# Scans of a state-space block: reordered copies on ScalarE, later skip products, and four lower bounds issued early

## The chip, the cores and the metric

The kernel runs on one Trainium2 chip, the same program on all 8 cores. Each core computes 2 of the 16 batches and nothing passes between cores. The metric is the device time of the slowest core in microseconds (us).

## What is computed

Two layers, each added to its input. Per batch: 128 tokens, 128 features.

```python
# layer 0: four steps of attention over a graph with typed edges
for t in range(4):
    k, q, v = lin(concat(x, ctx, pl * pc))          # v, k scaled by a command vector
    e = leaky(edge score by type); prob = softmax(e)
    x_ctx = lin(concat(ctx, prob @ v))               # "context" of the next step
x = x + lin(concat(x, x_ctx))
# layer 1: convolution, norm, and a clipped scan over time
xr, gate = split(x @ W_in.T); xn = norm(silu(conv(xr + cond)))       # 256 columns
Bm, Cm, dt = split(xn @ W_xproj.T, 3)                                 # 16 states each
h = clip(h * Ad + Bd * xn, -10, 10)      for each time, 16 states x 256 columns
y = einsum(C, h) + D * xn
x = x + (y * silu(gate)) @ W_out.T
```

## The kernel before

Everything is written out by hand: one instruction stream per engine, each carried out in its own order, held together by semaphores. The attention comes first: 8 slots `n` (4 steps by 2 batches `b`), in which TensorE runs `rows_and_values(n)`, `turn(n - 1)` (a transpose of the probabilities PR), `scores(n)`, `context(n - 1)`, `values(n)`. Inside `rows_and_values(n)`, `kept_context(n - 1)` puts one product (two in the last step, n - 1 >= 6) of the old context into a PSUM bank that `context(n - 1)` adds to; it stands between the second and the third of the score rows, which waits for PP from VectorE (`joint`).

Then the scan layer. The 2 x 256 x 16 recurrences of a core are cut into 16 units `u` of 512 (UNITS, 8 per batch); a unit is four groups of 128 recurrences. The state is carried as a running sum held between two bounds that move with time. Per unit:

- E(u), the outer product of XN and BT, 128 x 512: `outer_dve` on VectorE for units 0, 9, 10, `outer_pool` on GpSimd for 1 to 4, 8, 11, and `outer_states` on ScalarE for the rest;
- `upper(u)` on TensorE: four running sums (TRI times E) and the upper bound (BITS times Y) into one PSUM bank; ScalarE copies the bank to HI (its own `upper(u)`); `lower(u)` on TensorE then adds the lower bound to the same bank;
- `scan(u)` on VectorE: four clipped scans, PSUM and HI to V;
- `weigh(u)` on GpSimd: V times CR, back into HI (unit 15 on VectorE);
- `collect(u)` on TensorE: four small products (HI times a selection) that add into the y of the batch half.

`upper(u)` and `lower(u - 1)` alternate on TensorE, and a table `side` hangs other steps behind a unit. Two of these are of interest. `skip_part(b)` begins the y of batch b with XD(b) (XN reordered, times D), which GpSimd makes: `reorder` writes XQ in two copies, `skip` multiplies them. `add_linear(b)` adds MT(b) times XQ(b). `collect` may only add to a y that `skip_part` has begun. On VectorE `gate` makes Z from a finished y, `project_out` multiplies it by W_out, and `result` writes OUT. GpSimd's queue, SP's queue and the others have no planner; the order is the order of the code. SP's queue is idle in the scans and nothing is moved on it.

The steps that the prediction speaks of are in the functions below, under the names used here; `scan_bank(u)` (L278) gives units four PSUM banks in turn, and `outer` and `weighted` (L282, L287) are shared by VectorE and GpSimd.

Of the kernel before, what the change touches and what calls it, by code (L numbers as in the profile page):

```python
# [18 lines left out]
ACT = mybir.ActivationFunctionType  # L19
# [29 lines left out]
MAGIC = 1597463007.0  # L49
ROOT_STEPS = 3  # L50
NV = 6
WARM = (8, 6, 2, 1, 4, 4)
ACT_RUNS = ((5, 8), (12, 16))
NBANKS = 4
# [29 lines left out]
def build_program(nc, xT, adj, w128, mask, rows, ind, bits, small, w16, out):  # L84
    with ExitStack() as ctx:
# [226 lines left out]
        def _(pe):  # L312
# [80 lines left out]
            def value_part(n, c):  # L393
                x = mm(bank[U_BANK[n % B]][:, VP], w("wv", c * D, (c + 1) * D), parts(n)[c], c == 1, c == 2)
                if c == 2:
                    x.then_inc(s["v_product"], 1)
# [73 lines left out]
            def rows_and_values(n):  # L470
                if n > 0:
                    third_part(n)
                else:
                    pe.wait_ge(s["arep_ready"], 2)
                if n == 1:
                    pe.wait_ge(s["arep_b1_ready"], 2)
                if n < B:
                    score_rows(n, 0)
                score_rows(n, 1)
                if n >= B:  # L480
                    kept_context(n - 1)
                pe.wait_ge(s["pp_ready"], n + 1)
                score_rows(n, 2).then_inc(s["rows_product"], 1)
                value_part(n, 1)
                value_part(n, 2)

            def entity_rows():

# [141 lines left out]
            def project_out(b, c):  # L630
# [3 lines left out]
                if c == OC - 1:  # L634
# [28 lines left out]
            side = {0: lambda: turn_convolved(1), 1: lambda: (project(1), rows_of_bc(0)), 2: lambda: (weights_everywhere(0), linear_part(0)),  # L663
                    3: lambda: turn_decay(1), 4: lambda: turn_products(1), 5: lambda: (skip_part(0), add_linear(0)),
                    7: lambda: (rows_of_bc(1), collects(0, 3)),
                    8: lambda: (weights_everywhere(1), linear_part(1), collect(3)), 9: lambda: (skip_part(1), add_linear(1)),
                    11: lambda: collects(4, 8), 13: lambda: [project_out(0, c) for c in range(OC)], 14: lambda: collects(8, 11), 15: lambda: collect(11)}
            for u in range(UNITS):
                upper(u)
                if u >= 1:  # L670
                    lower(u - 1)
                if u in side:
                    side[u]()
            lower(UNITS - 1)
            collects(12, UNITS - 1)
            project_out(B - 1, 0)
# [4 lines left out]
        def _(v):  # L681
# [345 lines left out]
            for u in range(UPB + 1, UNITS):  # L1027
                scan(u)
                if u == UPB + 3:
                    gate(0, 1)  # L1030
                if u == UNITS - 2:
                    result(0)
                    gate(B - 1, 0)
            v.wait_ge(s["v_ready"], UNITS)
# [6 lines left out]
        def _(act):  # L1041
# [107 lines left out]
            def keep_weights(b):  # L1149
                act.wait_ge(s["cr_product"], b + 1)  # L1150
                a_(CR[:, b, :], bank[6 + b][:, 256:256 + S], ACT.Copy).then_inc(s["cr_ready"], 1)

            def upper(u):
                act.wait_ge(s["hi_product"], u + 1)
                a_(HI[:, u, :], scan_bank(u), ACT.Copy).then_inc(s["hi_ready"], 1)
# [32 lines left out]
            squares(1)  # L1188
            upper(3)
            outer_states(0, 12, 4)  # L1190
            first_part(1)
            upper(4)
            second_part(1)
# [5 lines left out]
            upper(7)  # L1199
            keep_rows(1)  # L1200
            outer_states(1, 4, 2)
            upper(8)
            keep_weights(1)
            outer_states(1, 6, 3)
# [7 lines left out]
        @block.gpsimd  # L1212
        def _(pool):
            tt, ts = nc.gpsimd.tensor_tensor, nc.gpsimd.tensor_scalar
            for i, x in enumerate((1.0, 1.0, -1.0, -0.5, 0.5)):
                x = nc.gpsimd.memset(consts[:, i:i + 1], x)
            x.then_inc(s["consts_ready"], 1)
            nc.gpsimd.memset(zero[:], 0.0).then_inc(s["zeroed"], 1)
            nc.gpsimd.memset(X1[:, :, 0:PAD], 0.0).then_inc(s["x1_padded"], 1)
            nc.gpsimd.memset(Y3[:], 0.0).then_inc(s["y3_blank"], 1)  # L1220
            pool.wait_ge(s["bits_loaded"], 16)
            nc.gpsimd.tensor_copy(IDENT[:], ident_bf).then_inc(s["ident_ready"], 1)  # L1222
            pool.wait_ge(s["row_bias_kept"], 1)
            pool.wait_ge(s["pick_ready"], 1)
            for t in range(1, T_ITER):
                ts(left_bias[:, B * t:B * (t + 1)], row_bias[:, B * t:B * (t + 1)], pick[:, 2 * t:2 * t + 1], pick[:, 2 * t + 1:2 * t + 2],
                   ALU.mult, ALU.add).then_inc(s["step_bias_ready"], 1)
                ts(right_bias[:, B * t:B * (t + 1)], row_bias[:, B * t:B * (t + 1)], pick[:, 2 * t + 1:2 * t + 2], pick[:, 2 * t:2 * t + 1],
                   ALU.mult, ALU.add).then_inc(s["step_bias_ready"], 1)
            pool.wait_ge(s["step_bias_ready"], 2 * (T_ITER - 1))  # L1230
            pool.wait_ge(s["pkpv_ready"], 2)
            pool.wait_ge(s["pv_bias_ready"], 1)
            pool.wait_ge(s["xvals_kept"], 1)
            for n in range(B, SLOTS):
                t, b = n // B, n % B
                ts(VXB[:, n, :], XVALS[:, b, :], pv[:, n:n + 1], pvb[:, n:n + 1], ALU.mult, ALU.add).then_inc(s["xvals_ready"], 1)
                pool.wait_ge(s["xrows_kept"], 1)
                ts(XRB[:, n, :], XROWS[:, b, :], pick[:, 2 * t + 1:2 * t + 2], right_bias[:, n:n + 1], ALU.mult, ALU.add).then_inc(s["xsides_ready"], 1)
                ts(XLB[:, n, :], XROWS[:, b, :], pick[:, 2 * t:2 * t + 1], left_bias[:, n:n + 1], ALU.mult, ALU.add).then_inc(s["xsides_ready"], 1)
            pool.wait_ge(s["alog_tanh"], 1)  # L1240
            ts(nA[:, 1, :], nA[:, 0, :], -0.01, None, ALU.mult).then_inc(s["na_ready"], 1)
            pool.wait_ge(s["small_loaded"], 16)
            tt(TE[:], cond_rows, conv_rows.rearrange("p (o c) -> p o c", o=1).broadcast_to((TAPS + 1, B, DI)), ALU.mult).then_inc(s["te_ready"], 1)
            pool.wait_ge(s["rows_loaded"], 16)
            pool.wait_ge(s["w7_loaded"], 16)
            for k in range(TAPS):
                tt(WIN4[:, k, :], w("winx"), row("conv", k * DI, (k + 1) * DI), ALU.mult).then_inc(s["win4_ready"], 1)
            def reorder(b, c):

                pool.wait_ge(s["xn_ready"], b + 1)  # L1250
                nc.gpsimd.tensor_copy(XQ[:, b, c * P:(c + 1) * P].rearrange("p (g j q) -> p j g q", j=GU, q=CG),  # L1251
                                      XN[:, b, c * P:(c + 1) * P].rearrange("p (j g q) -> p j g q", j=GU, q=CG)).then_inc(s["xq_ready"], 1)

            def skip(b):

                pool.wait_ge(s["xq_ready"], OC * (b + 1))
                tt(XD[:, b, :], XQ[:, b, :], row("dskip"), ALU.mult).then_inc(s["xd_ready"], 1)  # L1257

            def norm_root(b):

                pool.wait_ge(s["variance_ready"], b + 1)
                tt(root[:, 0, b:b + 1], root_of[:, 0, b:b + 1], consts[:, 3:4], ALU.pow).then_inc(s["norm_root"], 1)  # L1262

            def cap_root(b):

                pool.wait_ge(s["squares_summed"], b + 1)
                ts(root_of[:, 1, b:b + 1], ssq[:, b:b + 1], 1.0, None, ALU.min).then_inc(s["square_capped"], 1)
                pool.wait_ge(s["square_capped"], b + 1)
                tt(root[:, 1, b:b + 1], root_of[:, 1, b:b + 1], consts[:, 4:5], ALU.pow).then_inc(s["cap_root"], 1)

            pool.wait_ge(s["consts_ready"], 1)
            norm_root(0)
            cap_root(0)
            def outer_pool(u):

                pool.wait_ge(s["bt_ready"], u // UPB + 1)
                pool.wait_ge(s["xn_ready"], u // UPB + 1)
                outer(nc.gpsimd, u).then_inc(s["e_pool_ready"], 1)

            def weigh(u):  # L1280

                pool.wait_ge(s["cr_ready"], u // UPB + 1)
                pool.wait_ge(s["v_ready"], u + 1)
                weighted(nc.gpsimd, u).then_inc(s["q_ready"], 1)

            pool.wait_ge(s["rest_ready"], 1)
            outer_pool(1)
            outer_pool(2)
            norm_root(1)
            outer_pool(3)  # L1290
            outer_pool(4)
            for c in range(OC):
                reorder(0, c)
            skip(0)
            weigh(0)
            cap_root(1)
            weigh(1)
            weigh(2)
            outer_pool(8)
            weigh(3)  # L1300
            outer_pool(11)
            weigh(4)
            reorder(1, 0)
            weigh(5)
            reorder(1, 1)
            weigh(6)
            skip(1)
            for u in range(7, UNITS - 1):
                weigh(u)


# [96 lines left out]
```

## Time and profile before

| | us |
|---|---|
| median of 3 runs (lowest, highest) | 94.92 (94.6, 95.18) |
| the profiled execution, slowest core | 95.18 |
| its span, first to last instruction (core 2) | 93.4 |
| spans of the 8 cores | 92.2 to 93.4 |
| busy in the span: TensorE / VectorE / GpSimd / ScalarE | 84.0 / 65.0 / 46.9 / 41.1 |
| instructions in the span | 1998 |

The profile is of the slowest core, core 2; its times count from the first instruction. 1.78 us of the execution's 95.18 lie around the span. TensorE is called PE in rows, VectorE DVE, ScalarE ACT, GpSimd POOL; PEld is the load of a stationary matrix. A row of the timeline is a run of equal instructions: start, duration, engine, line, output and inputs, count, and in brackets the idle time before it with what ended it. A product of fp32 shows as two MATMULs, so "x8" is the four products of one unit. The ends of matmuls are modelled, so the distance from one start to the next is the better price of TensorE's work. The attention ends at 44, the scans start at 53 and the last output is written at 91.4.

### The profile page before, as it was taken

The numbers are of one execution on the slowest core, as the hardware profiler recorded it, in microseconds if no ns is written. First come the engines' busy times: TensorE is split into PE (matmuls) and PEld (weight loads), VectorE is DVE, ScalarE is ACT, GpSimd is POOL, SyncE is SP. The second block draws the span as 40 slices with busy tenths as digits, with TensorE's granted clock in tenths as the row PEclk, the third lists the DMA queues.
The fourth block names the chain that finished last, engine by engine and source line by source line (L and its number), as shares of the span: only waits on it lengthen the run. The fifth ranks groups of instructions, "written<-read, shape, count | busy, mean of one in ns | idle before, by whom it ended". The sixth has DMA issues, their size and how long they took to land.

```text
span 93.4 us, 1998 instructions; the slowest of 8 cores (92.2 to 93.4 us)
## 1 busy us (share of the span) xinstructions
PE 84.0 (90%) x693; PEld 63.5 (68%) x693; DVE 65.0 (70%) x221; ACT 41.1 (44%) x127; POOL 46.9 (50%) x76
## 2 busy tenths in 40 slices
PE   5999998999996999999999999999999599999470
PEld 2437796877875779785877677877777397775230
DVE  4020559786788788678177888999989928675951
ACT  6002325534425243342444599996557635432000
POOL 3000106999996000000021199999999966496500
PEclk9999999999999999999999999999999999999997
DMA  1888167970000000000000000000000000000101
GB/s 37 153 208 264 61 160 174 186 274 4 0 0 0 7 0 0 4 0 0 0 7 0 0 0 4 4 0 0 7 0 0 0 0 7 0 0 0 28 0 28
DMA packets 2091, 3.77 MB, mean 40 GB/s; under 512 B 257, under 2 KB 1298, under 8 KB 2082
## 3 DMA queue, kind: packets, MB, share of 16 engines
q1 hardware_dynamic: 1648, 3.29, 13.9%
q10 hardware_dynamic: 434, 0.36, 1.6%
q8 instruction: 5, 0.08, 0.4%
q14 instruction: 4, 0.03, 0.1%
HBM read 3.52 MB, written 0.13 MB: 39 GB/s over the span
## 4 chain that ended last, share of the span: by engine, by line
PE 50%; POOL 18%; DVE 17%; issue 11%; ACT 0%; POOLq 0%; DVEq 0%
PE banks L314 49%; POOL HI L289 7%; POOL E L284 5%; DVE V L970 3%; DVE ES L773 3%; POOL XD L1257 2%; POOL XQ L1251 2%; POOL root L1262 1%; DVE L L689 1%; DVE L L686 1%; PE banks L416 1%; DVE HI L289 1%; DVE Z L689 1%; DVE WXG L686 1%; DVE EL L689 1%
## 5 line engine op out<-in xcount | busy, mean ns | idle before, releaser
L970 DVE TENSOR_TENSOR_SCAN V<-banks,HI 128x128 f32<-128x128 f32 x64 | 21.4, 399 | 5.3 <-PE banks L314 5.3
L289 POOL TENSOR_TENSOR HI<-V,CR 128x512 f32<-128x512 f32 x15 | 19.0, 1272 | 4.9 <-DVE V L970 4.8
L314 PE MATMUL banks<-TRI,E 128*128 128x128 f32 x128 | 17.6, 281 | 0.0
L314 PEld LDWEIGHTS banks<-TRI,E 128*128 128x128 f32 x128 | 15.8, 191 | 2.0 <-issue 1.3
L1043 ACT ACTIVATE HI<-banks 128x512 f32<-128x512 f32 x16 | 9.5, 592 | 10.7 <-PE banks L314 10.4
L1262 POOL TENSOR_TENSOR root<-root_of,consts 128x1 f32<-128x1 f32 x2 | 1.3, 653 | 18.8 <-DVE root_of L686 18.8
L314 PE MATMUL banks<-idle 128*128 128x512 bf16 x25 | 9.2, 512 | 1.0 <-DVE idle L691 1.0
L1043 ACT ACTIVATE E<-XN,BT 128x96 f32<-128x96 f32 (+1 forms) x32 | 10.0, 377 | 0.0
L314 PE MATMUL banks<-Y,BITS 128*128 128x512 bf16 x32 | 9.7, 380 | 0.3
L314 PE MATMUL banks<-XC,W 128*128 128x128 f32 x44 | 9.3, 293 | 0.0
L773 DVE TENSOR_REDUCE ES<-banks 128x128 f32<-128x512 f32 x8 | 5.5, 691 | 2.7 <-PE banks L314 2.7
L284 POOL TENSOR_TENSOR E<-XN,BT 128x512 f32<-128x512 f32 x6 | 6.3, 1064 | 2.1 <-DVE banks L689 2.1
L314 PEld LDWEIGHTS banks<-XC,W 128*128 128x128 f32 x44 | 6.7, 190 | 0.6 <-DVE WXC L689 0.2
L314 PE MATMUL banks<-HI,W 128*32 128x128 f32 x128 | 5.2, 279 | 1.6 <-POOL HI L289 1.4
L314 PEld LDWEIGHTS banks<-idle 128*128 128x128 bf16 x25 | 3.0, 132 | 4.6 <-issue 3.1
L314 PEld LDWEIGHTS banks<-HI,W 128*32 128x32 f32 x128 | 3.0, 109 | 3.9 <-POOL HI L289 1.9
L1043 ACT ACTIVATE U<-banks 128x128 f32<-128x128 f32 x8 | 2.2, 277 | 7.3 <-PE banks L314 7.3
L1043 ACT ACTIVATE EX<-EL,nmax 128x128 f32<-128x128 f32 x8 | 3.2, 402 | 4.2 <-DVE nmax L782 4.2
L1222 POOL CAST IDENT<-BITS 128x128 f32<-128x128 bf16 x1 | 0.3, 289 | 9.4 <-DMA BITS<-bits 9.4
L314 PE MATMUL banks<-R,L 8*128 8x128 f32 x64 | 4.0, 321 | 0.7 <-DVE L L686 0.2
L1043 ACT ACTIVATE PR<-EX,rsum 128x128 f32<-128x128 f32 x8 | 3.2, 402 | 3.1 <-DVE rsum L786 3.1
L314 PE MATMUL banks<-PP,AREP 128*104 128x128 f32 x16 | 3.5, 302 | 0.9 <-DVE PP L689 0.9
(175 smaller groups left out, 173.2 us busy)
## 6 DMA issues: line engine op xcount, KB each, us to landing
ROWS<-rows SPq DMA_DIRECT2D x1, 912.0 KB, 7.8
W<-w SPq DMA_DIRECT2D x2, 256.0 KB, 5.4
W<-w SPq DMA_DIRECT2D x1, 512.0 KB, 8.6
W<-w SPq DMA_DIRECT2D x2, 192.0 KB, 7.0
W<-w SPq DMA_DIRECT2D x1, 320.0 KB, 7.4
W<-w SPq DMA_DIRECT2D x1, 288.0 KB, 3.3
XT<-xT ACTq DMA_DIRECT2D x1, 128.0 KB, 4.3
ADJ<-adj ACTq DMA_DIRECT2D x1, 128.0 KB, 5.5
```

Source lines behind the costliest of these rows:

```text
L284: return e.tensor_tensor(E[:, u, first * P:(first + groups) * P].rearrange("p (g n c) -> p g n c", n=NST, c=CG), x4, b4, ALU.mult)
L289: return e.tensor_tensor(HI[:, u, :].rearrange("p (g t) -> p g t", g=GU), V[:, u % NV, :].rearrange("p (g t) -> p g t", g=GU), CR[:, u // ...
L314: return nc.tensor.matmul(o, a, b, start=start, stop=stop, **k)
L416: nc.tensor.transpose(bank[U_BANK[n % B]][:, TP], PR[:, n, :], ident).then_inc(s["p_turned"], 1)
L686: return nc.vector.tensor_scalar(o, a, s1, s2, op0) if op1 is None else nc.vector.tensor_scalar(o, a, s1, s2, op0, op1)
L689: return nc.vector.scalar_tensor_tensor(out=o, in0=a, scalar=sc, in1=b, op0=op0, op1=op1)
L773: nc.vector.tensor_reduce(ES[:, n, :], banks[:, 0:TYPES, cols(n % B)].rearrange("p k j -> p j k"), AX.X, ALU.max).then_inc(s["es_ready"], 1)
L970: x = nc.vector.tensor_tensor_scan(V[:, u % NV, cols(g)], scan_bank(u)[:, cols(g)], HI[:, u, cols(g)], 0.0, ALU.max, ALU.min)
L1043: return nc.scalar.activation(o, i, f, bias=bias, scale=scale, **k)
L1251: nc.gpsimd.tensor_copy(XQ[:, b, c * P:(c + 1) * P].rearrange("p (g j q) -> p j g q", j=GU, q=CG), XN[:, b, c * P:(c + 1) * P].rearrange(" ...
L1257: tt(XD[:, b, :], XQ[:, b, :], row("dskip"), ALU.mult).then_inc(s["xd_ready"], 1)
L1262: tt(root[:, 0, b:b + 1], root_of[:, 0, b:b + 1], consts[:, 3:4], ALU.pow).then_inc(s["norm_root"], 1)
```

## The change

`reorder` leaves GpSimd for ScalarE (four copies of 128 x 128, two behind the last column group of batch 0 and two behind the third group of batch 1). On GpSimd `skip(0)` goes from ahead of `weigh(0)` to behind `outer_pool(8)`, and `skip(1)` from behind `weigh(6)` to behind `weigh(7)`. On TensorE `skip_part(1)` and `add_linear(1)` go from unit 9 to unit 10; the lower bounds of units 7, 11, 13 and 14 are issued behind the unit's own side steps, so ahead of the next unit's sums and no longer behind them; `collect(11)` joins 8 to 10 in unit 14. On VectorE `result(0)` and `gate(1, 0)` go one scan forward. In the attention `kept_context(n - 1)` goes behind the value products.

```diff
+LOW_FIRST = (7, 11, 13, 14)
...
@@ rows_and_values(n), TensorE
-                if n >= B:
-                    kept_context(n - 1)
                 pe.wait_ge(s["pp_ready"], n + 1)
                 score_rows(n, 2).then_inc(s["rows_product"], 1)
                 value_part(n, 1)
                 value_part(n, 2)
+                if n >= B:
+                    kept_context(n - 1)
@@ TensorE, the units
-                    8: lambda: (weights_everywhere(1), linear_part(1), collect(3)), 9: lambda: (skip_part(1), add_linear(1)),
-                    11: lambda: collects(4, 8), 13: lambda: [project_out(0, c) for c in range(OC)], 14: lambda: collects(8, 11), 15: lambda: collect(11)}
+                    8: lambda: (weights_everywhere(1), linear_part(1), collect(3)), 10: lambda: (skip_part(1), add_linear(1)),
+                    11: lambda: collects(4, 8), 13: lambda: [project_out(0, c) for c in range(OC)], 14: lambda: collects(8, 12)}
             for u in range(UNITS):
                 upper(u)
-                if u >= 1:
+                if u >= 1 and u - 1 not in LOW_FIRST:
                     lower(u - 1)
                 if u in side:
                     side[u]()
+                if u in LOW_FIRST:
+                    lower(u)
@@ VectorE, the last loop
-                if u == UNITS - 2:
+                if u == UNITS - 3:
                     result(0)
                     gate(B - 1, 0)
@@ ScalarE
+            def reorder(b):
+
+                act.wait_ge(s["xn_ready"], b + 1)
+                for c in range(OC):
+                    a_(XQ[:, b, c * P:(c + 1) * P].rearrange("p (g j q) -> p j g q", j=GU, q=CG),
+                       XN[:, b, c * P:(c + 1) * P].rearrange("p (j g q) -> p j g q", j=GU, q=CG), ACT.Copy).then_inc(s["xq_ready"], 1)
...
             outer_states(0, 12, 4)
+            reorder(0)
             first_part(1)
...
             outer_states(1, 4, 2)
+            reorder(1)
             upper(8)
@@ GpSimd
-            for c in range(OC):
-                reorder(0, c)
-            skip(0)
             weigh(0)
             cap_root(1)
             weigh(1)
             weigh(2)
             outer_pool(8)
+            skip(0)
             weigh(3)
             outer_pool(11)
             weigh(4)
-            reorder(1, 0)
             weigh(5)
-            reorder(1, 1)
             weigh(6)
+            weigh(7)
             skip(1)
-            for u in range(7, UNITS - 1):
+            for u in range(8, UNITS - 1):
                 weigh(u)
```

How GpSimd's queue stands from the outer products of units 3 and 4 on, first before, then after the change (E is `outer_pool`, XQ is `reorder`, XD is `skip`, HI<-V,CR is `weigh`, root_of and root are the capped norm of batch 1):

```order
L284 TENSOR_TENSOR E<-XN,BT 128x512 x2
L1251 COPY XQ<-XN 128x4x4x8 x2
L1257 TENSOR_TENSOR XD<-XQ,ROWS 128x256
L289 TENSOR_TENSOR HI<-V,CR 128x512
L1267 TENSOR_SCALAR root_of<-ssq 128x1
L1269 TENSOR_TENSOR root<-root_of,consts 128x1
L289 TENSOR_TENSOR HI<-V,CR 128x512 x2
L284 TENSOR_TENSOR E<-XN,BT 128x512
```

```order
L285 TENSOR_TENSOR E<-XN,BT 128x512 x2
L290 TENSOR_TENSOR HI<-V,CR 128x512
L1273 TENSOR_SCALAR root_of<-ssq 128x1
L1275 TENSOR_TENSOR root<-root_of,consts 128x1
L290 TENSOR_TENSOR HI<-V,CR 128x512 x2
L285 TENSOR_TENSOR E<-XN,BT 128x512
L1263 TENSOR_TENSOR XD<-XQ,ROWS 128x256
L290 TENSOR_TENSOR HI<-V,CR 128x512
```

The first skip product went from two copies behind the outer products of units 3 and 4 to behind weigh(2) and the outer product of unit 8; the copies are gone.

How TensorE's stream stands around the second skip product, first before, from the skip product of batch 1 to the first projection, then after the change, from the sums of unit 10 on (XD and MT<-XQ are `skip_part` and `add_linear`, TRI,E the sums of a unit, Y,BITS a bound, HI,W `collect`, Z,W `project_out`):

```order
L314 MATMUL banks<-IDENT,XD 128x128 x2
L314 MATMUL banks<-MT,XQ 128x128 x2
L314 MATMUL banks<-TRI,E 128x128 x4
L314 MATMUL banks<-Y,BITS 128x512 x2
L314 MATMUL banks<-TRI,E 128x128 x4
L314 MATMUL banks<-Y,BITS 128x512 x2
L314 MATMUL banks<-HI,W 32x128 x16
L314 MATMUL banks<-TRI,E 128x128 x4
L314 MATMUL banks<-Y,BITS 128x512 x2
L314 MATMUL banks<-TRI,E 128x128 x4
L314 MATMUL banks<-Y,BITS 128x512 x2
L314 MATMUL banks<-Z,W 128x128 x2
```

```order
L315 MATMUL banks<-TRI,E 128x128 x4
L315 MATMUL banks<-Y,BITS 128x512 x2
L315 MATMUL banks<-IDENT,XD 128x128 x2
L315 MATMUL banks<-MT,XQ 128x128 x2
L315 MATMUL banks<-TRI,E 128x128 x4
L315 MATMUL banks<-Y,BITS 128x512 x2
L315 MATMUL banks<-HI,W 32x128 x16
L315 MATMUL banks<-Y,BITS 128x512
L315 MATMUL banks<-TRI,E 128x128 x4
L315 MATMUL banks<-Y,BITS 128x512
L315 MATMUL banks<-TRI,E 128x128 x4
L315 MATMUL banks<-Y,BITS 128x512 x2
```

The skip product now stands behind the sums of unit 10 and the lower bound of unit 9, and single bounds follow the collects and precede the next sums.

## Rows read from the trace of the kernel before

**Rows 1.** Timeline of TensorE, core 2, from unit 6 to the end.

```profile
63.90 0.68 PE L314 MATMUL banks<-IDENT,XD 128*128 128x128 f32 x4
...
72.13 0.59 PE L314 MATMUL banks<-Y,BITS 128*128 128x512 bf16 x2
73.83 0.71 PE L314 MATMUL banks<-IDENT,XD 128*128 128x128 f32 x4 [1.10 <-POOL XD L1257]
...
74.82 1.06 PE L314 MATMUL banks<-TRI,E 128*128 128x128 f32 x8
...
77.56 1.08 PE L314 MATMUL banks<-HI,W 128*32 128x128 f32 x32
78.58 1.16 PE L314 MATMUL banks<-TRI,E 128*128 128x128 f32 x8
...
80.00 1.05 PE L314 MATMUL banks<-TRI,E 128*128 128x128 f32 x8
80.89 0.59 PE L314 MATMUL banks<-Y,BITS 128*128 128x512 bf16 x2
81.32 0.97 PE L314 MATMUL banks<-Z,W 128*128 128x128 f32 x4
82.13 1.06 PE L314 MATMUL banks<-TRI,E 128*128 128x128 f32 x8
...
84.34 1.16 PE L314 MATMUL banks<-TRI,E 128*128 128x128 f32 x8
...
86.41 0.39 PE L314 MATMUL banks<-Y,BITS 128*128 128x512 bf16 x1
```

**Rows 2.** Timeline of VectorE, core 2, scans of units 2, 7, 11, 15, and E(9), E(10).

```profile
61.32 1.33 DVE L970 TENSOR_TENSOR_SCAN V<-banks,HI 128x128 f32<-128x128 f32 x4
...
69.02 0.78 DVE L284 TENSOR_TENSOR E<-XN,BT 128x512 f32<-128x512 f32 x1
70.25 1.36 DVE L970 TENSOR_TENSOR_SCAN V<-banks,HI 128x128 f32<-128x128 f32 x4 [0.45 <-PE banks L314]
...
71.71 1.48 DVE L284 TENSOR_TENSOR E<-XN,BT 128x512 f32<-128x512 f32 x1
...
80.20 1.37 DVE L970 TENSOR_TENSOR_SCAN V<-banks,HI 128x128 f32<-128x128 f32 x4 [1.16 <-PE banks L314]
...
87.63 1.36 DVE L970 TENSOR_TENSOR_SCAN V<-banks,HI 128x128 f32<-128x128 f32 x4
```

**Rows 3.** Groups of GpSimd by line, 53 to 94 us: count, busy us, mean ns, idle before.

```profile
L289 POOL TENSOR_TENSOR HI<-V,CR 128x512 f32<-128x512 f32 x15 | 19.0, 1272 | 4.9 <-DVE V L970 4.8
L284 POOL TENSOR_TENSOR E<-XN,BT 128x512 f32<-128x512 f32 x6 | 6.3, 1064 | 2.1 <-DVE banks L689 2.1
...
L1251 POOL COPY XQ<-XN 128x128 f32<-128x128 f32 x4 | 1.8, 452 | 0.0
```

**Rows 4.** Timeline of GpSimd, core 2: both skip products and the weighings of units 6 and 11.

```profile
59.43 0.73 POOL L1257 TENSOR_TENSOR XD<-XQ,ROWS 128x256 f32<-128x256 f32 x1
...
71.37 1.26 POOL L289 TENSOR_TENSOR HI<-V,CR 128x512 f32<-128x512 f32 x1
72.61 1.17 POOL L1257 TENSOR_TENSOR XD<-XQ,ROWS 128x256 f32<-128x256 f32 x1
...
81.71 1.27 POOL L289 TENSOR_TENSOR HI<-V,CR 128x512 f32<-128x512 f32 x1 [1.26 <-DVE V L970]
```

**Rows 5.** Timeline of TensorE, core 2, last slot of the attention.

```profile
41.03 0.39 PE L314 MATMUL banks<-XT,W 128*128 128x128 f32 x2
...
41.48 0.41 PE L314 MATMUL banks<-PP,AREP 128*104 128x128 f32 x2
```

**Rows 6.** Timeline of TensorE, core 5, the two last projections.

```profile
88.56 0.49 PE L314 MATMUL banks<-Z,W 128*128 128x128 f32 x2
...
90.25 0.79 PE L314 MATMUL banks<-Z,W 128*128 128x128 f32 x2 [0.41 <-DVE Z L689]
```

**Rows 7.** Core 5, busy by stretch: PE, PEld, DVE, ACT, POOL, granted clock, DMA.

```profile
89.00:91.00 2.00, 1.46 (x11) 0.70 (x10) 0.41 (x2) 0.00 (x0) 0.00 (x0) 0.53 0.00 0
```

More of the change, by code:

```diff
@@ L1247, in _ @@
                 tt(WIN4[:, k, :], w("winx"), row("conv", k * DI, (k + 1) * DI), ALU.mult).then_inc(s["win4_ready"], 1)
[L1248 to L1252, printed above, removed]
             def skip(b):
```

## Prediction

> **What bounds the kernel now.** I read the timeline of TensorE in the scans first. From unit 6 on it is the pacemaker: a unit's sums take 0.89 (80.00 to 80.89), its two bounds 0.43 (80.89 to 81.32), four collects 1.02 (77.56 to 78.58), and these follow each other almost without a gap [rows 1]. The one long stall is at the second skip product: the bounds ahead of it begin at 72.13, so TensorE is free at 72.56, but the product starts at 73.83, held by XD from GpSimd: 1.27 us [rows 1]. The reader is to see next why XD was late. GpSimd's 15 weighings take 1.27 each, its outer products 1.06, its four reordering copies 1.8 together [rows 3], and XD(1) itself took 1.17 where XD(0) took 0.73 [rows 4]. Last the end: the lower bound of unit 15 is written at 86.41 + 0.39 = 86.80, but its scan starts at 87.63 [rows 1, 2], because VectorE still has the scan of unit 14, OUT and Z in hand. So TensorE sets the pace up to unit 14, and the last unit has 0.83 us of slack on TensorE's side.
>
> **The sum goes against the profiled execution**, 95.18 us. The median of the runs shown is 94.92, 0.26 lower; I take that off at the end.
>
> **The copies.** Four copies leave GpSimd, 1.8 us [rows 3], and go to ScalarE, where they stand between copies of the units' banks. They delay HI(4) and the split of batch 1's decay by one pair of copies. That is hidden as long as TensorE has to wait for XD(0) anyway, which it does (next part); without this cover the lower bound of unit 4 would be late by what a pair takes, 0 to 0.9 us by GpSimd's mean of 0.45 [rows 3]. I take 0.
>
> **Skip product of batch 0: a new stall.** TensorE still asks for XD(0) behind unit 5, at 63.90 [rows 1]. Before, XD(0) ran from 59.43 and was long done [rows 4]. Now weigh(2) and the outer product of unit 8 are ahead of it on GpSimd. weigh(2) needs the scan of unit 2, which ends at 61.32 + 1.33 = 62.65 [rows 2]; GpSimd starts a weighing 0.14 after its scan (80.20 + 1.37 = 81.57 against 81.71) [rows 2, 4], so at 62.79. Then 62.79 + 1.27 + 1.06 + 0.73 = 65.85, and 0.05 later (72.61 + 1.17 = 73.78 against 73.83) [rows 1, 4] TensorE may start: 65.90. That is 2.00 later than before, with everything of units 6 to 15 queued behind it, and VectorE runs dry after unit 4.
>
> **Skip product of batch 1: the old stall goes.** From the first skip product to the sums of unit 10 took 74.82 - 63.90 = 10.92, of which 1.27 was the stall and 0.99 (73.83 to 74.82) the second skip and linear products [rows 1]. Both leave this stretch: 65.90 + 8.66 = 74.56 for the sums of unit 10, 0.26 earlier than before. TensorE asks for XD(1) another 0.89 + 0.43 later, at 75.88.
>
> Whether XD(1) is there hangs on VectorE and GpSimd. The lower bound of unit 5 is written at 65.90 + 0.99 + 0.89 + 0.22 + 0.38 = 68.4; two scans of 1.3, E(9) of 0.8 [rows 2], and unit 7 is scanned from about 71.8. What follows is a race. E(10) comes to its turn 1.46 after that scan began (70.25 to 71.71), weigh(7) 1.51 after (80.20 to 81.71) [rows 2, 4]. In the trace the two kinds exclude each other: E(10) took 1.48 instead of E(9)'s 0.78, ending 0.56 after weigh(6) did (71.37 + 1.26 = 72.63), and XD(1), issued at 72.61 while E(10) still waited its turn, took 1.17 instead of 0.73 [rows 2, 4]. So the one that comes first holds the other up. I take E(10) first, by 0.05: it ends near 74.0, in time for its sums at 74.56; weigh(7) then runs to 75.3, XD(1) to 76.0, and TensorE starts at 76.05, a wait of 0.17. The sums of unit 11 start at 76.05 + 0.99 = 77.04; before, 74.82 + 0.89 + 0.43 = 76.14. So 0.90 late.
>
> The Trainium skill ("SBUF — State Buffer", section "Who interferes with whom") says that a VectorE instruction with two SBUF inputs and a GpSimd instruction that reads SBUF contend for a shared interface, and that issue order decides which of them blocks. The rows above agree. By the rule the time is 95.2 in the one order and that of the second rival in the other, as by the rows.
>
> **Lower bounds first, units 11 to 15.** A lower bound needs ScalarE's copy of its bank. For unit 15 it came 86.41 - 84.34 - 0.89 - 0.22 = 0.96 after the upper bound was issued [rows 1]. The side steps now between them are about as long (four collects 1.02; a lower bound and two projections 0.22 + 0.81), so the four early bounds wait for little. Up to the sums of unit 15 TensorE has four sums (3.56), nine bounds (1.94), eight collects (2.04) and the projections (81.32 to 82.13, 0.81) [rows 1]: 8.35, so 85.39. Before it was 84.34: 1.05 late, since the bound of unit 14 (0.22) and collect(11) (0.26) now come ahead.
>
> **The end.** The last lower bound ends 86.80 - 84.34 = 2.46 after these sums start: 87.85. VectorE is by then free: OUT and Z went behind scan 13, where it would wait for TensorE anyway, as collect(11) and the bound of unit 14 stand in this order on TensorE. The last scan starts at 87.88 against 87.63: **+0.25**. What follows it is unchanged. So a new stall of 2.0 is paid by an old one of 1.27 and by most of the slack of 0.83.
>
> **Kept contexts.** The pair of the last slot holds TensorE from 41.03 to 41.48, and the product with PP starts at once [rows 5], so PP was waiting for it, for a little at least. Behind the value products the pair delays the transpose and the scores instead. Ends: -0.1 and +0.45, the whole pair [rows 5]. In the slots before it is one product, half as long, between waits for other engines. I take **+0.1**.
>
> Sum: 95.18 + 0.25 + 0.10 = 95.53, less 0.26: 95.27. Handovers overlap by some hundredths that I counted in full: **95.2 us**.
>
> **Rivals.**
> 1. *Faster: TensorE makes up more.* The pieces of the stretch of 8.66 sum to some 0.3 less; if these gaps close, if weigh(7) and E(10) overlap so that XD(1) is not waited for (0.17), if the last kept context gains 0.1 instead of costing 0.1, and if collect(11) saves 0.1 in the group, that is 0.77 less: 94.5. For it: the pieces sum to less than the stretch. Against: it needs all four at once. Chance 0.23.
> 2. *Slower: weigh(7) beats E(10).* Place: VectorE behind scan 7. weigh(7) holds GpSimd from 73.31 to 74.58, E(10) ends at 75.28, the sums of unit 10 start at 75.33. XD(1) is then no longer waited for: 75.33 + 1.32 + 0.99 = 77.64 for unit 11, 0.60 over 77.04. Time 95.8. It decides once E(10) comes more than 0.05 later against the end of scan 7 than in the rows. Chance 0.20.
> 3. *Slower: the clock falls in the new stall.* On core 5 the granted clock was 0.53 from 89 to 91, nearly its lower level of 1.2 GHz, behind a stretch in which TensorE mostly waited; a pair of projections took 0.79 instead of 0.49 [rows 6, 7]. At that ratio, 1.6, a unit's sums and bounds take 2.1 instead of 1.32; two units cost 1.6: 96.8. Against: the clock of this trace stayed at full through the old stall of 1.27. Chance 0.07. The Trainium skill ("TensorE: Matmul & The Clock Gate", section "Why this matters for your kernels") warns of idle gaps between bursts of products for this reason; the old stall shows no such cost.
>
> That the change does nothing is excluded by the order of the streams: XD(0) does move.
>
> **How the numbers follow.** About 0.5%, 0.47 us, is what a measurement of this kernel can tell from no change: below 94.45 is faster, above 95.39 slower. Forecast 0.50, mostly within (0.02 faster, 0.40 same, 0.08 slower, for the upper end of the kept contexts); rival 1 0.23 (0.16 faster, 0.07 same); rival 2 0.20 (0.05 same, 0.15 slower); rival 3 0.07 slower. Sum: faster 0.18, same 0.52, slower 0.30. The range reaches from below rival 1 to above rival 2, 94.2 to 96.0; rival 3 stays outside. The forecast's own range is 94.8 to 95.6.
>
> **What would show it.** Right: TensorE idle before the first skip product until XD(0), about 2 us, and under 0.3 before the second; VectorE idle about 1.8 behind scan 4; E(10) near 0.8 long with weigh(7) stretched; no wait of VectorE for OUT or Z between scans 14 and 15; the last scan held by the last lower bound. Wrong: no stall at the first skip product, an E(10) of about 2 us, a granted clock under full between 64 and 86, or another slot 7 length than before plus 0.2.

## The result and the profile after

The changed kernel takes **96.59 us** (median of 4 runs, 96.47 to 96.78) against 95.03 for the kernel before, measured alongside: a ratio of 1.015, 95% interval 1.0127 to 1.0173. It is slower, above the forecast of 95.2 and its range.

The cores come first (span in us, mean granted TensorE clock), of the changed kernel's profiled execution (96.47 us):

```profile
core 0: 93.9 us, clock 0.979
core 1: 94.7 us, clock 0.959
core 2: 93.3 us, clock 0.993
...
core 4: 94.1 us, clock 0.979
...
core 6: 93.7 us, clock 0.976
core 7: 93.3 us, clock 0.993
```

Four cores, 0, 1, 4 and 6, have a lower mean clock. Core 1, the slowest, tells why. TensorE's timeline there, around the first skip product:

```profile
62.67 0.59 PE L315 MATMUL banks<-Y,BITS 128*128 128x512 bf16 x2
65.14 0.71 PE L315 MATMUL banks<-IDENT,XD 128*128 128x128 f32 x4 [1.88 <-POOL XD L1263]
65.69 0.61 PE L315 MATMUL banks<-MT,XQ 128*128 128x128 f32 x4
66.14 1.56 PE L315 MATMUL banks<-TRI,E 128*128 128x128 f32 x8
67.49 1.06 PE L315 MATMUL banks<-Y,BITS 128*128 128x512 bf16 x2
68.34 1.82 PE L315 MATMUL banks<-TRI,E 128*128 128x128 f32 x8
70.00 0.59 PE L315 MATMUL banks<-Y,BITS 128*128 128x512 bf16 x2
```

The stall of 1.88 is there, as forecast. But behind it the sums of unit 6 take 1.35 to the next start (66.14 to 67.49) and its bounds 0.85 (67.49 to 68.34), where a unit took 0.89 and 0.43 [rows 1]. The view by stretches of the same core (columns as in [rows 7]) shows the clock:

```profile
64.00:66.00 2.00, 0.86 (x7) 0.86 (x8) 2.00 (x8) 1.14 (x4) 2.00 (x3) 1.00 0.00 0
66.00:68.00 2.00, 2.00 (x13) 1.66 (x12) 0.46 (x2) 0.00 (x0) 2.00 (x3) 0.63 0.04 8
68.00:70.00 2.00, 2.00 (x10) 1.90 (x9) 1.37 (x4) 1.18 (x3) 0.61 (x1) 0.52 0.00 0
70.00:72.00 2.00, 2.00 (x34) 1.31 (x32) 1.37 (x5) 1.58 (x6) 1.27 (x1) 1.00 0.00 0
```

0.52 is nearly the lower of the two levels, 1.2 instead of 2.4 GHz; TensorE had waited from 63.26 to 65.14. The Trainium skill ("TensorE: Matmul & The Clock Gate", section "Why this matters for your kernels") warns of idle gaps between bursts of products; its row there names longer gaps than this one. Here 1.88 was enough on four of the eight cores, and the measurement decides. Core 2 has the same stall and keeps the clock, so it shows what the change does without that. One of its stretches, and TensorE there:

```profile
66.00:68.00 2.00, 2.00 (x17) 1.96 (x18) 1.31 (x5) 0.00 (x0) 2.00 (x2) 1.00 0.04 8
```

```profile
65.98 0.71 PE L315 MATMUL banks<-IDENT,XD 128*128 128x128 f32 x4 [1.88 <-POOL XD L1263]
...
66.98 1.06 PE L315 MATMUL banks<-TRI,E 128*128 128x128 f32 x8
...
74.58 1.05 PE L315 MATMUL banks<-TRI,E 128*128 128x128 f32 x8
...
75.90 0.61 PE L315 MATMUL banks<-IDENT,XD 128*128 128x128 f32 x4
...
76.79 1.06 PE L315 MATMUL banks<-TRI,E 128*128 128x128 f32 x8
...
85.18 1.05 PE L315 MATMUL banks<-TRI,E 128*128 128x128 f32 x8
...
87.14 0.39 PE L315 MATMUL banks<-Y,BITS 128*128 128x512 bf16 x1 [0.69 <-ACT HI L1046]
```

No wait stands before the second skip product at 75.90; before it was 1.10 to 1.27 [rows 1]. GpSimd and then VectorE of the same core show the late first product, the race of weigh(7) with E(10), and the last scan:

```profile
64.13 1.12 POOL L285 TENSOR_TENSOR E<-XN,BT 128x512 f32<-128x512 f32 x1
65.21 0.72 POOL L1263 TENSOR_TENSOR XD<-XQ,ROWS 128x256 f32<-128x256 f32 x1
...
73.27 1.77 POOL L290 TENSOR_TENSOR HI<-V,CR 128x512 f32<-128x512 f32 x1 [0.29 <-DVE V L973]
74.99 0.73 POOL L1263 TENSOR_TENSOR XD<-XQ,ROWS 128x256 f32<-128x256 f32 x1
```

```profile
63.12 1.21 DVE L692 SCALAR_TENSOR_TENSOR banks<-p,W,inv 48x128 f32<-48x128 bf16 x1
...
73.22 0.68 DVE L285 TENSOR_TENSOR E<-XN,BT 128x512 f32<-128x512 f32 x1
...
87.57 1.36 DVE L973 TENSOR_TENSOR_SCAN V<-banks,HI 128x128 f32<-128x128 f32 x4 [0.82 <-PE banks L315]
```

E(10) came 0.05 ahead of weigh(7), took 0.68 and stretched the other from 1.27 to 1.77: the side that the forecast took.

A table by stage, each from the one execution that was profiled. It is worked out from starts of VectorE's rows: "attention" is from the first to the last reduce into ES, "scans" from the first scan of unit 0 to the end of the last output, on cores whose clock stayed full there. The two last columns are what a core loses where its clock fell (time, on the number of cores), behind the first skip product (scans of units 4 to 8) or behind the last scan. The stages of E4 are those of three cores, as TensorE's mean clock was 0.91 to 0.95 on four others in its profiled execution and a fifth has stages as long as theirs, and E1 has none, as a matmul of the sums took 681 ns on core 0 in its profiled execution where it takes 281 before.

| kernel | time (ratio, 95% interval) | attention | scans | lost at the stall | lost at the end |
|---|---|---|---|---|---|
| before | 95.03 to 95.23 alongside these runs | 27.6 | 34.79 | none | 0.16 to 0.53 on 3 |
| changed | 96.59 (1.0127 to 1.0173) | 27.85 | 34.48 | 1.65 on 4 cores | 0.54 on 1 |
| E1 kept contexts old | 95.93 (1.0051 to 1.009) | | | | |
| E2 skip product early | 94.55 (0.988 to 0.9945) | 27.83 | 33.43 | none | 0.42 to 0.52 on 3 |
| E3 products of zeros in the stall | 95.16 (0.9969 to 1.0021) | 27.84 | 34.50 | none | none |
| E4 stall of 0.86 | 94.58 (0.9874 to 0.9956) | 27.87 | 33.87 | none | none |
| E5 E2 and E1 | 94.07 (0.9862 to 0.9903) | 27.6 | 33.41 | none | 0.48 on 2 |
| E6 E5, no early bounds | 95.37 (1.0011 to 1.0029) | 27.6 | 34.14 | none | 1.0 to 1.1 on 3 |
| E7 before, copies alone | 95.12 (0.996 to 1.0002) | 27.6 | 34.21 | none | 0.1 to 0.77 on 4 |
| E8 E5, zeros at the end | 93.89 (0.9849 to 0.989) | 27.6 | 33.43 | none | none |
| E9 before, late skip product alone | 97.35 (1.0148 to 1.0276) | 27.6 (29.7 on one core) | 35.40 | 1.64 on 2 | 0.06 and 0.83 on 2 |
| E10 before, zeros at the end | 95.14 (0.9954 to 1.0001) | 27.6 | 34.78 | none | none |
| E11 E3, no early bounds | 96.5 (1.0088 to 1.0179) | 27.85 | | none | all 8: from the last scan on 4.19 to 4.81 |
| E12 E8, second skip product as before | 93.92 (0.9813 to 0.9898) | 27.6 | 33.51 | none | none |

So with a full clock the change is 0.31 shorter in the scans and 0.25 longer in the attention: nearly nothing in sum. Core 1, the slowest, loses 1.65 behind the stall and 0.54 at the end on top. It begins the attention 0.86 earlier than the slowest core before (14.70 against 15.56 from the span's start), so the spans differ by 1.3 (94.7 against 93.4) and not by 2.1.

### The profile page after: what moved, and what is told of

Same layout as the page of the kernel before. It is cut to its first block, busy times and chain, and to the rows that moved or that the text cites. A ratio compares the mean times of both kernels' runs of the same rounds, so it can differ in the third digit from the quotient of the medians.

```text
span 94.7 us, 1998 instructions; the slowest of 8 cores (92.6 to 94.7 us)
## 1 busy us (share of the span) xinstructions
PE 84.0 (89%) x693; PEld 64.5 (68%) x693; DVE 64.8 (68%) x221; ACT 41.9 (44%) x131; POOL 45.9 (48%) x72
## 4 chain that ended last, share of the span: by engine, by line
PE 65%; DVE 18%; POOL 7%; issue 5%; ACT 2%; DVEq 0%; POOLq 0%
PE banks L315 63%; POOL HI L290 4%; DVE ES L776 4%; DVE PP L692 2%; DVE V L973 1%; POOL E L285 1%; DVE L L689 1%; DVE XS L692 1%; DVE EL L692 1%; DVE HI L290 1%; POOL XD L1263 1%; PE banks L417 1%; DVE WXG L689 1%; ACT HI L1046 1%; POOL root L1268 1%
## 5 line engine op out<-in xcount | busy, mean ns | idle before, releaser
L290 POOL TENSOR_TENSOR HI<-V,CR 128x512 f32<-128x512 f32 x15 | 19.8, 1323 | 6.8 <-DVE V L973 6.1
L315 PE MATMUL banks<-TRI,E 128*128 128x128 f32 x128 | 18.6, 292 | 0.0
L315 PEld LDWEIGHTS banks<-TRI,E 128*128 128x128 f32 x128 | 17.4, 205 | 1.6 <-issue 0.7
L315 PE MATMUL banks<-Y,BITS 128*128 128x512 bf16 x32 | 10.9, 397 | 0.9 <-ACT HI L1046 0.7
L315 PE MATMUL banks<-idle 128*128 128x512 bf16 x25 | 8.3, 470 | 1.0 <-DVE idle L694 1.0
L315 PEld LDWEIGHTS banks<-Y,BITS 128*128 128x128 bf16 x32 | 3.3, 103 | 2.4 <-ACT HI L1046 1.3
L315 PEld LDWEIGHTS banks<-PP,AREP 128*104 128x104 f32 x16 | 2.1, 168 | 3.8 <-DVE PP L692 3.8
```

Source lines behind the costliest of these rows:

```text
L290: return e.tensor_tensor(HI[:, u, :].rearrange("p (g t) -> p g t", g=GU), V[:, u % NV, :].rearrange("p (g t) -> p g t", g=GU), CR[:, u // ...
L315: return nc.tensor.matmul(o, a, b, start=start, stop=stop, **k)
```

## The experiments

Theory A: the clock's fall in the new stall is the loss. Theory B: the stall itself is.

**E1, kept contexts in their old place.**

```diff
                 score_rows(n, 1)
+                if n >= B:
+                    kept_context(n - 1)
                 pe.wait_ge(s["pp_ready"], n + 1)
...
-                if n >= B:
-                    kept_context(n - 1)
```

> The changed kernel with one part undone: the kept context goes back between the second and the third score product of a slot. Both theories leave the scans alone: theory A (the loss is the clock's fall in the stall at the first skip product, 1.65 us on the cores where it falls, while the stall itself is paid back later) and theory B (the loss is the stall of 1.88 itself, with the queue behind it; the clock's fall only marks cores that are late anyway). What it tells is the price of the kept contexts. From the first to the last reduce of the attention the trace had 27.6 before and 27.85 after: if the move made that, this kernel is 0.25 under the changed one, 96.3, and this stretch is 27.6 again; if the forecast's 0.1 was right, 96.5.

95.93: 0.66 less by the medians, more than either number. The last slot shows the price, in the attention of the changed kernel, core 2, TensorE:

```profile
41.42 0.47 PE L315 MATMUL banks<-PP,AREP 128*104 128x128 f32 x2 [0.23 <-DVE PP L692]
...
42.17 0.39 PE L315 MATMUL banks<-XT,W 128*128 128x128 f32 x2
42.40 0.39 PE L315 MATMUL banks<-XC,F 128*128 128x128 f32 x2
```

TensorE now idles 0.23 for PP, and the pair that filled this wait [rows 5] comes behind it; the last slot takes 3.97 instead of 3.74, all others are unchanged. What the other 0.4 of E1 is stays open: the mean clock of its slowest core is 0.976 to 0.980 in at least seven of eleven executions, that of the changed kernel 0.959 or 0.960 in three of four, so the two kinds of loss may have met on one core less often; that is argued, not shown.

**E2, the skip product early on GpSimd.**

```diff
             weigh(1)
+            skip(0)
             weigh(2)
             outer_pool(8)
-            skip(0)
```

> The changed kernel with one part moved: the product for batch 0's skip stands ahead of GpSimd's weighing of unit 2, where its copies are there (their second ends near 61.95), so XD(0) is done near 62.8 and TensorE, which asks at 63.3, waits for nothing. Theory A: the stall of 1.88 and with it the clock's fall of 1.65 go, granted clock full from 60 to 86 on all cores; 93.3 if the end takes all of the stall's return, 94.5 if the end is held by other work. Theory B: the stall alone goes, at most 1.88: 94.6 at best, and the clock may still fall on some cores.

94.55, 2.0 under the changed kernel. TensorE, core 3: no wait, and units at full pace.

```profile
62.40 0.59 PE L315 MATMUL banks<-Y,BITS 128*128 128x512 bf16 x2
62.94 0.68 PE L315 MATMUL banks<-IDENT,XD 128*128 128x128 f32 x4
...
63.91 1.06 PE L315 MATMUL banks<-TRI,E 128*128 128x128 f32 x8
64.80 0.59 PE L315 MATMUL banks<-Y,BITS 128*128 128x512 bf16 x2
```

This is A's weaker case and just under the 94.6 that B allows, so E2 alone doesn't tell them apart. At full clock the scans are 1.05 shorter. The slowest cores are now those that lose it at the end, as core 2 in the view by stretches:

```profile
88.00:90.00 2.00, 0.96 (x10) 0.41 (x10) 0.99 (x2) 0.00 (x0) 0.00 (x0) 0.72 0.00 0
90.00:92.00 2.00, 0.55 (x2) 0.25 (x2) 0.29 (x1) 0.00 (x0) 0.00 (x0) 0.50 0.10 30
```

**E3, TensorE kept busy in the stall.** The products' result is overwritten by unit 6.

```diff
+            def warm_in(n, u):
+                pe.wait_ge(s["v_ready"], u - NBANKS + 1)
+                stay_warm(n, (u + 2) % NBANKS)
...
-5: lambda: (skip_part(0), add_linear(0)),
+5: lambda: (warm_in(8, 6), skip_part(0), add_linear(0)),
```

> The changed kernel with eight products of zeros on TensorE right ahead of the first skip product, into the bank that unit 6 overwrites; nothing reads them. They take some 1.7 of the 1.88 that TensorE waits there, so XD(0) and all behind it come as in the changed kernel. Theory A: the granted clock stays full after the stall on all cores, units 6 and 7 keep their length, and the slowest core is 1.5 earlier: 94.9 to 95.0, no slower than the kernel before by more than 0.3. Theory B: the stall is the loss, and it is still there: 96.4, or 96.5 and more if the products delay the skip product.

95.16, as theory A gives; B is out. TensorE of core 1, and its stretches:

```profile
63.15 1.89 PE L315 MATMUL banks<-idle 128*128 128x512 bf16 x8
65.20 0.71 PE L315 MATMUL banks<-IDENT,XD 128*128 128x128 f32 x4 [0.17 <-POOL XD L1268]
...
66.20 1.06 PE L315 MATMUL banks<-TRI,E 128*128 128x128 f32 x8
```

```profile
66.00:68.00 2.00, 2.00 (x19) 1.84 (x18) 0.80 (x3) 0.49 (x1) 2.00 (x3) 1.00 0.03 8
68.00:70.00 2.00, 2.00 (x35) 1.33 (x34) 2.00 (x7) 1.85 (x7) 1.45 (x2) 1.00 0.00 0
```

XD(0) comes as late as in the changed kernel, the stages are equal to 0.03, and 1.43 us of the time are gone with the clock's fall. One trace alone could mislead here, since its cores start at 14.76 or later, where the changed kernel's cores kept the clock too. The mean clocks of all executions bear it out: of the changed kernel's 32 (eight cores, four executions) 17 are at 0.980 or below, of E3's 96 only three. One of these three, a core at 0.956 (96.04 us), has its like in single executions of E4 (95.38) and of the kernel before (96.22). These were not traced, so where the clock fell there stays open.

**E4, a shorter stall.**

```diff
             weigh(2)
+            skip(0)
             outer_pool(8)
-            skip(0)
```

> The changed kernel with the product for batch 0's skip one place earlier on GpSimd: behind the weighing of unit 2, but ahead of the outer product of unit 8 (1.06). XD(0) is then written near 64.05 and TensorE waits 0.8 for it instead of 1.88. In the kernel before, stalls of 1.1 to 1.27 at the second skip product left the clock at full. Theory A: the clock stays full on all cores, and the time is 94.9 less up to 1.06: 93.9 to 94.9. Theory B: the time falls by the stall's share alone, 96.5 - 1.06 = 95.4.

94.58, inside A's range. TensorE, core 2:

```profile
64.40 0.71 PE L315 MATMUL banks<-IDENT,XD 128*128 128x128 f32 x4 [0.86 <-POOL XD L1263]
```

The wait is 0.86, no core of the trace went to the lower level behind it, and the scans are 0.61 shorter than with 1.88.

**E5, E2 with E1.**

> The kernel with the early skip product (94.55), and the kept contexts back in their old place too. In the traces of the changed kernel and of the three with a changed scan part the last slot of the attention takes 3.97 instead of 3.74, and the slots before it are as they were. If that 0.23 is the move's whole price, the attention takes 27.6 again and the time is 94.3, the best so far. If the move also gave something back later (the score products of the last slot sooner), the time stays at 94.5.

94.07; the attention takes 27.6 again. The intervals of E2 and E5 overlap, so the 0.23 stands on the stage, not on the times.

**E6, without the early lower bounds.**

```diff
-LOW_FIRST = (7, 11, 13, 14)
+LOW_FIRST = ()
```

> The last kernel with the lower bounds of units 7, 11, 13 and 14 back behind the next unit's sums; collects 8 to 11 stay together. With an early lower bound the scan of unit 14 began at 84.42, behind a bound at 84.00, with the sums of unit 15 from 84.22. Theory 1 (the early bounds carry part of the gain): the bound of unit 14 comes 1.1 later, the scan of unit 14 with it, the last scan some 0.3 later, and the early starts at 8, 12 and 14 go as well: 0.3 to 0.8 slower, 94.6 to 95.1. Theory 2 (by the forecast's step, the early bounds only push the sums of unit 15 back and the slack at the end swallows it): no change, 94.2 to 94.4.

95.37, more than both theories gave. TensorE, core 3, at the end:

```profile
85.07 0.39 PE L315 MATMUL banks<-Y,BITS 128*128 128x512 bf16 x1 [0.47 <-ACT HI L1046]
85.39 0.65 PE L315 MATMUL banks<-HI,W 128*32 128x128 f32 x16
87.46 0.42 PE L315 MATMUL banks<-HI,W 128*32 128x128 f32 x8 [1.43 <-POOL HI L290]
```

The scan of unit 14 is late, so GpSimd's last weighing is, and TensorE waits 1.43 for it. That is 0.73 in the scans at full clock, and the longer wait doubles what the end loses where the clock falls (1.08 instead of 0.48): 1.3 together.

**E7, the copies alone in the kernel before.** `reorder` on ScalarE as in the change, `skip(0)` behind `weigh(1)`, all else as before.

> The kernel before with one part of the change: the four copies on ScalarE, and, as they are not there sooner, the product for batch 0's skip behind GpSimd's weighing of unit 1 and ahead of that of unit 2. The second skip product stays behind the weighing of unit 6 and TensorE asks for it at unit 9; the bounds, the collects and the kept contexts are as before. GpSimd is freed of 1.8. Theory 1 (the stall at the second skip product was set by GpSimd's work): XD(1) comes up to 0.9 earlier, the stall of 1.27 shrinks to some 0.4, and the time is 94.2 to 94.9. Theory 2 (it was set by the scan of unit 6, which the weighing waits for): the stall stays within 0.3 of what it was, and the time is 95.0, as before.

Both, in a way. TensorE's wait at the second skip product, core 3:

```profile
72.26 0.71 PE L314 MATMUL banks<-IDENT,XD 128*128 128x128 f32 x4 [0.62 <-POOL XD L1260]
```

It is 0.62 where it was 1.10 [rows 1], and the scans are 0.58 shorter on full-clock cores, yet the time is the same: the slowest cores of this run are two that lose 0.65 and 0.77 at the end, while before the slowest, core 2, lost nothing.

**E8, E5 with zeros near the end.**

```diff
+            warm_in(3, UNITS)
             lower(UNITS - 1)
...
             project_out(B - 1, 0)
+            warm_in(3, UNITS)
             collect(UNITS - 1)
```

> The kernel with the early skip product and the old kept contexts, and six products of zeros on TensorE near the end, three ahead of the last lower bound and three behind the first of the last projections, in gaps of 0.69 and 0.65, into the bank of unit 12, which nothing reads any more. On three of eight cores of the kernel with the early skip product the clock had fallen by 90, and the last part took 4.26 instead of 3.81; these were the slowest cores. If the products keep the clock up: no core with a long end, 93.85, 0.45 under the same kernel without them. If the clock falls all the same, because the last gaps behind the collects stay: 94.3. If a product holds up the bound or the collect behind it: 0.1 to 0.3 more.

93.89, the best. No core's mean clock is under 0.995. TensorE, core 0:

```profile
84.42 0.81 PE L315 MATMUL banks<-idle 128*128 128x512 bf16 x3
85.27 0.39 PE L315 MATMUL banks<-Y,BITS 128*128 128x512 bf16 x1
...
87.03 0.81 PE L315 MATMUL banks<-idle 128*128 128x512 bf16 x3
87.84 0.43 PE L315 MATMUL banks<-HI,W 128*32 128x128 f32 x8
```

The loss is gone, but only 0.18 of the 0.48 shows in the medians (intervals overlap): with the clock kept, the slowest core is the one whose attention starts last.

**E9, the late skip product alone in the kernel before.**

```diff
-            skip(0)
             weigh(0)
...
             outer_pool(8)
+            skip(0)
```

> The kernel before with one part of the change: the product for batch 0's skip behind the outer product of unit 8 on GpSimd. The copies stay on GpSimd, the second skip product, the bounds, the collects and the kept contexts stay as they were. XD(0) then comes some 1.9 after TensorE asks, and nothing of what pays a stall back is in. If a stall of this size costs the clock wherever it is made (theory A): the clock falls behind the first skip product on some cores, 1.9 + 1.4 less what the stall at the second skip product gives back (at most 1.27): 97.3 to 98.5. If the clock's fall needed something else of the change (theory C): full clock there, 95.8 to 97.1.

97.35, theory A, at its lower end, and 0.83 of it is the slowest core's loss at the end. TensorE, core 3:

```profile
64.93 0.71 PE L314 MATMUL banks<-IDENT,XD 128*128 128x128 f32 x4 [2.00 <-POOL XD L1257]
...
65.93 1.53 PE L314 MATMUL banks<-TRI,E 128*128 128x128 f32 x8
...
75.26 0.61 PE L314 MATMUL banks<-IDENT,XD 128*128 128x128 f32 x4
```

The stall costs the clock on two cores without anything else of the change. At full clock it adds only 0.61 to the scans, since the second skip product is then no longer waited for: an early stall gives GpSimd the time that it lacked.

**E10, zeros at the end of the kernel before**, six ahead of `collect(14)`.

> The kernel before with six products of zeros (some 1.3) in its gap of 1.43 ahead of the collect of unit 14, where TensorE waits for GpSimd's last weighing; into the bank of unit 12, which nothing reads any more. If the clock's fall at the end costs the kernel before what its trace shows (last part 4.33 instead of 3.80 on the core where it fell first), no core has a long end and the time is 94.7 to 94.9. If the slowest core is slow for its start alone, 95.2 as before.

95.14: the second case, or nearly (interval 0.9954 to 1.0001). No core loses time at the end, and the slowest, core 1 at 93.3, is the one whose attention starts last (15.48 from the span's start, against 14.28 on the first).

**E11, E3 without the early bounds** (edits of E3 and E6).

> The changed kernel with the eight products of zeros ahead of the first skip product (95.16), and all lower bounds back behind the next unit's sums. By the forecast's step the early bounds put the sums of unit 15 later and slack swallows it: without them 94.9 to 95.2. By what the kernel without them and with the early skip product showed (the scan of unit 14 later, and TensorE held 1.43 by GpSimd's last weighing): 0.7 more, and up to 0.7 again where the clock falls in that longer gap: 95.9 to 96.5.

96.5: the forecast's reading of the early bounds falls. The last scan starts 1.12 later behind the first than in E3, and every core of the trace loses clock at the end.

**E12, E8 with batch 1's skip product as before.**

```diff
-10: lambda: (skip_part(1), add_linear(1)),
+9: lambda: (skip_part(1), add_linear(1)),
...
-            weigh(7)
             skip(1)
-            for u in range(8, UNITS - 1):
+            for u in range(7, UNITS - 1):
```

> The kernel with the early skip product, the old kept contexts and the products of zeros near the end (93.89), with batch 1's skip product back where it was: ahead of the weighing of unit 7 on GpSimd, asked for by TensorE at unit 9. In the run with the copies alone TensorE waited 0.62 for it there, against 0.16 at unit 10. If that stall lies on the path: 0.4 to 0.5 more, 94.3 to 94.4. If the order of the units' bounds makes up for it: 93.9.

93.92, no difference. TensorE waits 0.70 there instead of 0.16, and units 8 to 15 are only 0.09 longer.

## Why the prediction was wrong

- **The step that failed is the price of the new stall's clock.** The prediction paid 2.00 for the stall at full clock and left the clock's fall to its third rival, with a chance of 0.07, because "the clock of this trace stayed at full through the old stall of 1.27". The rival's mechanism and size were right (1.6 taken; 1.65 measured on a core, E3 1.43 in the time). Its chance was not: a stall of 1.27 that cost nothing says little of one of 1.88, and the metric is the slowest of eight cores, so it is enough that some lose the clock. That this rival's 96.8 lies near 96.59 is partly luck: it adds 1.6 to a sum that is 0.4 too high at full clock, and the slowest core also lost 0.54 at the end and had started 0.86 earlier.
- **The stall itself** was right: XD(0) by way of weigh(2) and E(8), a wait of 1.88 for 2.00. One thing behind it was not seen: weigh(2) held up a VectorE instruction (1.21 for 0.60), so scan 4 came 0.48 later and VectorE idled 1.20 behind it, not 1.8; TensorE was waiting anyway.
- **The race** went as taken: E(10) first, 0.68 long, weigh(7) 1.77. The Trainium skill ("SBUF — State Buffer", section "Who interferes with whom") has the later of the two blocked, and the trace agrees: weigh(7), 0.05 behind, is 0.50 longer.
- **The sum up to the last scan** was too high. On core 2, whose attention starts within 0.02 of the run before, the last scan starts at 87.57, where the forecast with its 0.1 for the kept contexts has 87.98. The kept contexts cost 0.13 more than that, so the scans' part was 0.54 too high: 0.15 in how late the first skip product makes TensorE (1.85 for 2.00), 0.17 the wait at 75.9 that did not come, 0.10 the skip and linear products of batch 1 (0.89 for 0.99), 0.11 the stretch from the last sums to the end of the last lower bound (2.35 for 2.46), the rest hundredths. So TensorE made up more than the sum had, as the first rival said, but of that rival's four pieces only the wait came; the stretch of 8.66 was still 8.60. That E3, which has the stall without the clock's fall, comes to 95.16 is no proof of the sum: its errors go both ways, and it took off 0.26 for a median of 94.92 where the kernel before took 95.03 to 95.23 in the later measurements.
- **The early bounds** were read as a debt of 1.05 at unit 15 that slack swallows. E6 and E11 show that they carry the end: without them scan 14 and GpSimd's last weighing are late, 0.73 at full clock.
- **The end** was right: the last scan waits for the last lower bound (0.82), and what follows it is unchanged at full clock, 3.80.
- **The kept contexts** cost 0.23 and not 0.1: the pair had filled the wait for PP almost to its end, so nearly nothing was gained by taking it away.

## What to carry to other kernels

A wait that an edit puts on TensorE has two prices, its own length and what the clock loses behind it; here the rest of the change earned the first back, though without it the scans are 1.05 shorter still (E2), and the second made the result. Before moving a producer back in a queue, find the latest place at which its reader still finds it done (E2), and where a wait must stay, fill it with products that nothing reads (E3). An order that looks late by one engine's sum can be early for another: follow the chain to the last weighing before calling slack free.

## What the runs showed of the hardware that was not expected

- The same stall, 1.88 on all eight cores, cost the clock on four of them. In the changed kernel these were the four that began the attention first (14.30 to 14.70 from the span's start; the others 14.78 to 15.54). In E9 cores at 14.60 and 15.13 lost it and cores at 14.98 and 15.06 did not, so the start alone doesn't decide; what does stays open.
- Products of zeros in the stall kept the clock: on core 1, 0.63 and 0.52 in the changed kernel became 1.00 and 1.00 in E3.
- The clock's fall at the end is worth 0.06 to 1.08 on a core, and which core has it changes with the kernel. So a gain of 0.58 in the scans (E7) can leave the time of the slowest core as it was.
